# Patch spectra and way back in four 64x64 tiles of the PE array, heads on separate partition halves

**Profile.** How to read it: one execution, slowest core, us unless ns; L and a number is a source line. 1 busy time by engine, 2 the same in 40 slices (tenths; PEclk the granted TensorE clock), 3 DMA queues, 4 the chain that set the end, 5 groups by cost and what they waited for, 6 DMA issues and landing times.

```text
span 1668.5 us, 21365 instructions
## 1 busy us (share of the span) xinstructions
PE 1607.4 (96%) x7094; PEld 1289.8 (77%) x7094; DVE 1492.5 (89%) x1113; ACT 1227.5 (74%) x975; POOL 18.8 (1%) x26
## 2 busy tenths in 40 slices
PE   2999999999999999999998999999999999999888
PEld 1777777777777777777776888888888888888676
DVE  6999889889889889898888999999999999999757
ACT  4978778877887887888766777777777777788521
POOL 0000000000000000000000000000000000000021
PEclk9999999999999999999998999999999999999979
DMA  6898988888888988989886999999999999999500
GB/s 263 330 335 325 339 325 332 329 328 329 329 331 326 339 322 335 329 326 334 326 331 233 376 376 377 376 377 375 384 377 376 377 372 375 422 385 382 222 1 26
DMA packets 75266, 544.42 MB, mean 326 GB/s; under 512 B 8370, under 2 KB 8499, under 8 KB 9396
## 3 DMA queue, kind: packets, MB, share of 16 engines
q1 hardware_dynamic: 74964, 542.96, 85.7%
q10 hardware_dynamic: 288, 1.28, 0.2%
HBM read 543.15 MB, written 1.05 MB: 326 GB/s over the span
## 4 chain that ended last, share of the span: by engine, by line
PE 94%; DVE 3%; ACT 1%; issue 1%; DMA 1%; POOL 0%; SPq 0%; DVEq 0%; ACTq 0%; POOLq 0%
PE bank L924 28%; PE bank L926 28%; PE bank L925 28%; PE bank L943 2%; PE bank L954 2%; PE bank L949 2%; PE bank L959 2%; PE bank L1091 1%; PE bank L990 1%; DVE w_lo L645 1%; PE bank L1047 1%; PE bank L1119 1%; DMA store<-in_x 1%; PE bank L1054 1%; ACT w_hi L361 0%
## 5 line engine op out<-in xcount | busy, mean ns | idle before, releaser
L645 DVE TENSOR_TENSOR w_lo<-arena,w_hi 128x2048 fp32r<-128x2048 f32 x512 | 1153.1, 2285 | 102.1 <-ACT w_hi L361 101.9
L361 ACT ACTIVATE w_hi<-arena 128x2048 fp32r<-128x2048 f32 x512 | 965.4, 1909 | 126.8 <-PE bank L926 117.4
L924 PE MATMUL bank<-w_hi,x_hi 128*128 128x512 f32 x1536 | 644.6, 420 | 4.6 <-DVE w_lo L645 2.7
L926 PE MATMUL bank<-w_hi,x_lo 128*128 128x512 f32 x1536 | 601.3, 391 | 0.0
L925 PE MATMUL bank<-w_lo,x_hi 128*128 128x512 f32 x1536 | 599.9, 391 | 0.0
L924 PEld LDWEIGHTS bank<-w_hi,x_hi 128*128 128x128 f32 x1536 | 288.8, 188 | 85.0 <-DVE w_lo L645 17.2
L925 PEld LDWEIGHTS bank<-w_lo,x_hi 128*128 128x128 f32 x1536 | 289.0, 188 | 79.4 <-issue 23.1
L926 PEld LDWEIGHTS bank<-w_hi,x_lo 128*128 128x128 f32 x1536 | 288.6, 188 | 62.4
L924 PE MATMUL bank<-w_hi,o_hi 128*128 128x512 f32 x512 | 205.0, 400 | 10.8 <-DVE w_lo L645 10.8
L926 PE MATMUL bank<-w_hi,o_lo 128*128 128x512 f32 x512 | 201.9, 394 | 0.0
L925 PE MATMUL bank<-w_lo,o_hi 128*128 128x512 f32 x512 | 201.4, 393 | 0.0
(11 more groups left out here) (141 smaller groups left out, 823.5 us busy)
## 6 DMA issues: line engine op xcount, KB each, us to landing
arena<-in_L_conv_Wq SPq DMA_DIRECT2D x128, 1024.0 KB, 4.8
arena<-in_L_conv_Wk SPq DMA_DIRECT2D x128, 1024.0 KB, 4.8
arena<-in_L_conv_Wv SPq DMA_DIRECT2D x128, 1024.0 KB, 4.8
arena<-in_L_conv_Wo SPq DMA_DIRECT2D x128, 1024.0 KB, 4.8
store<-in_L_conv_kernel SPq DMA_DIRECT2D x1, 2048.0 KB, 14.7
store<-in_end_const SPq DMA_DIRECT2D x1, 1556.0 KB
store<-in_x SPq DMA_DIRECT2D x2, 512.0 KB, 7.2
store<-in_L_conv_bo ACTq DMA_DIRECT2D x1, 1024.0 KB, 9.1
```

The lines of the kernel that those rows point to most:

```text
L361: s_.activation(w_hi[:, g, :], ring[:, slot, :], ACT.Copy).then_inc(hi_done, 1)
L645: v.tensor_tensor(w_lo[:, slot, :], ring[:, slot, :], w_hi[:, g, :].bitcast(f32), ALU.subtract).then_inc(lo_done, 1)
L924: t_.matmul(acc, a_hi, hi, start=start, stop=False)
L926: last = t_.matmul(acc, a_lo, hi, start=False, stop=stop)
```

**Starting point.**

| | before |
|---|---|
| median of 3 runs | 1670.88 us (1667.03 to 1675.39) |
| the profiled execution | 1670.29 us, span 1668.5 us |
| PE busy | 1607.4 us (96%) |
| VectorE busy | 1492.5 us (89%) |
| ScalarE busy | 1227.5 us (74%) |
| granted PE clock, mean | 0.988 |
| chain that ended last | PE 94%, VectorE 3%, ScalarE 1%, DMA 1% |
| HBM read | 543.15 MB, 326 GB/s over the span |

**Task.**

```python
# x: (2, 64, 64, 32); DIM = 32, HEADS = 8, patches of P = 8 by 8 pixels, 2*8*8 = 128 patches
xn = _ln(gn(x)) * scale + bias
q = proj_heads(xn, Wq, bq)                  # 128 patches x 2048 features, by 2048 x (32*64*8) weights
k = proj_heads(xn, Wk, bk)                  # the same size
v = proj_heads(xn, Wv, bv)
q_fft = jnp.fft.rfft2(_x_to_patch(q))       # over the 8x8 pixels of each patch, for each head and each of the 32 dims
k_fft = jnp.fft.rfft2(_x_to_patch(k))
out = jnp.fft.irfft2(q_fft * k_fft, s=(P, P))
out = _ln(_patch_to_x(out)) * scale2 + bias2      # over the 32 dims
y = patch_conv(v * out, Wo, bo) + x
x = x + y
x = x + gelu(spectral_conv(gn(x)) + gn(x) @ conv_w + conv_b)
```

**Change tried.** The two heads of a pair now lie on separate halves of the partitions (head h on 64h to 64h+63, pixels within), in `row_buf`, in the weights of o and in the biases. Each 128x128x512 fp32 matmul of a spectrum becomes four of 64x64x256, each on its own quarter of the PE array: rows by head, columns by half of the data. The way back becomes eight such matmuls, because its input is now two products (`prod_re`, `prod_im`), which the array sums in PSUM with two matrices; the third VectorE operation of the product and the two copies `k_swap` of ScalarE are gone. ScalarE copies the spectrum of q whole and then swapped in four pieces of 32 partitions (five operations in place of four). The spectra of q and of k now share two banks of PSUM, so the spectrum of k also waits until q's was copied and q's until the product was made. TensorE's waits for all three steps are placed ahead of the last matmul of the block before them.

```diff
-            def product(e):
+            def product_re(e):
+                dve.wait_ge(k_spec_mm, e + 1)
                 dve.wait_ge(q_spec_ready, e + 1)
                 need(dve, back_mm, e)
-                dve.wait_ge(k_swapped, e + 1)
-                v.tensor_tensor(prod_re[:, :], bank[K_SPEC][:, :], q_spec[:, :], ALU.mult)
-                v.tensor_tensor(prod_im[:, :], k_swap[:, :], q_swap[:, :], ALU.mult).then_inc(cross_ready, 1)
-                dve.wait_ge(cross_ready, e + 1)
-                v.tensor_tensor(prod_re[:, :], prod_re[:, :], prod_im[:, :], ALU.add).then_inc(prod_ready, 1)
+                v.tensor_tensor(halves(prod_re[:, :]), k_modes, halves(q_spec[:, :]), ALU.mult)
+
+            def product_im(e):
+                v.tensor_tensor(halves(prod_im[:, :]), k_modes, halves(q_swap[:, :]), ALU.mult).then_inc(prod_ready, 1)
...
-            def q_spectrum(d, part):
-                q = bank[Q_SPEC]
-                if part == 0:
-                    act.wait_ge(q_spec_mm, d + 1)
-                    need(act, prod_ready, d)
-                    s_.activation(q_spec[0:64, :], q[0:64, :], ACT.Copy)
-                    s_.activation(q_spec[64:128, :], q[0:64, :], ACT.Copy)
-                if part == 1:
-                    s_.activation(q_swap[0:64, :], q[64:128, :], ACT.Copy, scale=im_sign[64:128, :])
-                if part == 2:
-                    s_.activation(q_swap[64:128, :], q[64:128, :], ACT.Copy).then_inc(q_spec_ready, 1)
-
-            def swap_k(e):
-                act.wait_ge(k_spec_mm, e + 1)
-                s_.activation(k_swap[0:64, :], bank[K_SPEC][64:128, :], ACT.Copy)
-                s_.activation(k_swap[64:128, :], bank[K_SPEC][0:64, :], ACT.Copy).then_inc(k_swapped, 1)
+            def q_spectrum(d):
+                act.wait_ge(q_spec_mm, d + 1)
+                need(act, prod_ready, d)
+                s_.activation(halves(q_spec[:, :]), q_modes, ACT.Copy)
+                for quarter in range(4):
+                    dst, other = 32 * quarter, 32 * (quarter ^ 1)
+                    last = s_.activation(halves(q_swap[dst:dst + 32, :]), q_modes[other:other + 32], ACT.Copy)
+                last.then_inc(q_spec_ready, 1)
...
-            def blocks(tile, u, places):
+            def blocks(tile, u, places, waits=None):
...
                     t_.matmul(acc, a_hi, hi, start=start, stop=False)
                     t_.matmul(acc, a_hi, lo, start=False, stop=False)
+                    if waits and k == SUB - 1:
+                        waits()
                     last = t_.matmul(acc, a_lo, hi, start=False, stop=stop)
...
+            def spectrum(modes):
+                for h in range(2):
+                    rows = slice(64 * h, 64 * h + 64)
+                    for half in range(2):
+                        last = t_.matmul(modes[64 * half:64 * half + 64, h, :], fwd[rows], col_buf[rows, bass.ts(half, 256)],
+                                         start=True, stop=True)
+                return last
+
+            def q_spectrum_waits(d):
                 pe.wait_ge(col_ready, 2 * d + 1)
                 need(pe, q_spec_ready, d)
-                t_.matmul(bank[Q_SPEC][:, :], fwd, col_buf[:, :], start=True, stop=True).then_inc(q_spec_mm, 1)
+                need(pe, prod_ready, d)
+
+            def q_spectrum(d):
+                spectrum(q_modes).then_inc(q_spec_mm, 1)
+
+            def k_spectrum_waits(e):
+                pe.wait_ge(col_ready, 2 * e + 2)
+                pe.wait_ge(q_spec_ready, e + 1)
+                need(pe, prod_ready, e)
 
             def k_spectrum(e):
-                pe.wait_ge(col_ready, 2 * e + 2)
-                need(pe, prod_ready, e)
-                t_.matmul(bank[K_SPEC][:, :], fwd, col_buf[:, :], start=True, stop=True).then_inc(k_spec_mm, 1)
-
-            def back(e):
+                spectrum(k_modes).then_inc(k_spec_mm, 1)
+
+            def back_waits(e):
                 pe.wait_ge(prod_ready, e + 1)
                 need(pe, y_ready, e)
-                t_.matmul(bank[BACK][:, :], inv, prod_re[:, :], start=True, stop=True).then_inc(back_mm, 1)
+
+            def back(e):
+                for prod, mat, first in ((prod_re, inv_re, True), (prod_im, inv_im, False)):
+                    for half in range(2):
+                        rows = slice(64 * half, 64 * half + 64)
+                        for h in range(2):
+                            last = t_.matmul(back_y[64 * h:64 * h + 64, half, :], mat[rows], prod[rows, bass.ts(h, 256)],
+                                             start=first, stop=not first)
+                last.then_inc(back_mm, 1)
```

More of the change, by code:

```diff
@@ L45 @@
 K_AT = 24
-SMALL = 3 * DIM * CH + 2 + 2 * DIM + 1
+SMALL = 3 * DIM * CH + 2 + 2 * DIM
 def dft_constants():
@@ L60, in dft_constants @@
     ang = lambda uv: 2 * np.pi * ((uv[0] * pi + uv[1] * pj) % P) / P
-    fwd, inv = (np.zeros((PIX, PIX)) for _ in range(2))
+    fwd, inv_re, inv_im = (np.zeros((PIX, PIX)) for _ in range(3))
     half, singles = PIX // 2, len(own) // 2
[L63 to L66, removed]
+    for i, uv in enumerate(own):
+        r = i // singles * half + i % singles
+        fwd[:, r] = np.cos(ang(uv))
+        inv_re[r] = np.cos(ang(uv)) / PIX
     for i, uv in enumerate(pair):
@@ L69, in dft_constants @@
         fwd[:, r], fwd[:, half + r] = np.cos(ang(uv)), -np.sin(ang(uv))
[L70 to L82, removed]
+        inv_re[r], inv_re[half + r] = 2 * np.cos(ang(uv)) / PIX, -2 * np.cos(ang(uv)) / PIX
+        inv_im[r] = inv_im[half + r] = -2 * np.sin(ang(uv)) / PIX
+    both = lambda a: np.tile(a, (HP, 1))
+    start = [both(fwd), both(inv_re), both(inv_im), eye, batch_sum]
     gh, gw = np.divmod(np.arange(PIX), P)
@@ L147, in program @@
         x_lo = sb("x_lo", [128, KC, TOK], f32r)
-        k_swap_at = -(-nc.sbuf_base // 32) * 32
-        k_swap = sb("k_swap", [128, M])
-        o_hi = nc.alloc_sbuf_tensor_at("o_hi", [128, M], f32r, offset=k_swap_at)
+        o_hi = sb("o_hi", [128, M], f32r)
         o_lo = nc.alloc_sbuf_tensor_at("o_lo", [128, M], f32r, offset=q_swap_at)
@@ L159, in program @@
         sum_sq = sb("sum_sq", [128, M])
-        const = sb("const", [128, 4, 128])
+        const = sb("const", [128, 3 * PIX + 2 * 128])
         small = sb("small", [128, SMALL])
@@ L163, in program @@
         ln1_col = small[:, 3 * DIM * CH:3 * DIM * CH + 2]
-        ln2_row = small[:, 3 * DIM * CH + 2:SMALL - 1].rearrange("p (n d) -> p n d", n=2)
-        im_sign = small[:, SMALL - 1:SMALL]
+        ln2_row = small[:, 3 * DIM * CH + 2:].rearrange("p (n d) -> p n d", n=2)
         stat = sb("stat", [128, 256])
-        bank = [ctx.enter_context(nc.psum_tensor(f"bank{i}", [128, 512], f32)) for i in range(8)]
-        fwd, inv, ident, batch_mean = (const[:, i, :] for i in range(4))
-        Q_ACC, K_ACC, COL, Q_SPEC, K_SPEC, BACK, SQ = (0, 1, 2, 3, 4, 6, 7)
+        Q_ACC, K_ACC, COL, SPEC, BACK, SQ = (0, 1, 2, 3, 5, 7)
+        banks = ctx.enter_context(nc.psum_tensor("bank", [128, 8, 512], f32))
+        bank = [banks[:, i, :] for i in range(8)]
+        q_modes, k_modes = (banks[:, SPEC:SPEC + 2, 256 * i:256 * i + 256] for i in range(2))
+        back_y = banks[:, BACK:BACK + 2, 0:256]
+        halves = lambda a: a.rearrange("p (h n) -> p h n", h=2)
+        fwd, inv_re, inv_im = (const[:, bass.ts(i, PIX)] for i in range(3))
+        ident, batch_mean = (const[:, 3 * PIX + 128 * i:3 * PIX + 128 * i + 128] for i in range(2))
         Y0 = 4
@@ L252, in program @@
         q_spec_mm, q_spec_ready, k_spec_mm = sem("q_spec_mm"), sem("q_spec_ready"), sem("k_spec_mm")
-        k_swapped, cross_ready, prod_ready = sem("k_swapped"), sem("cross_ready"), sem("prod_ready")
-        back_mm, y_ready = sem("back_mm"), sem("y_ready")
+        prod_ready, back_mm, y_ready = sem("prod_ready"), sem("back_mm"), sem("y_ready")
         sq_ready, sums_ready = sem("sq_ready"), sem("sums_ready")
@@ L305, in _ @@
                 sp.dma_start(xt[:, h * FEAT // 2:(h + 1) * FEAT // 2], x[:, h * FEAT // 2:(h + 1) * FEAT // 2]).then_inc(x_in[h], 16)
-            sp.dma_start(const[:, :, :], start_const.rearrange("p (a b) -> p a b", a=4)).then_inc(const_in, 16)
+            sp.dma_start(const[:, :], start_const).then_inc(const_in, 16)
             qk(0)
@@ L387, in _ @@
                 s_.activation(x_hi[:, 4 * g:4 * g + 4, :].rearrange("p a b -> p (a b)"), x_at, ACT.Copy).then_inc(x_split, 1)
-            to_chunks = lambda buf: buf[:, :].rearrange("t (j p h) -> t p j h", j=CH, p=PIX)
+            to_chunks = lambda buf: buf[:, :].rearrange("t (j h p) -> t p j h", j=CH, h=HP)
             from_tile = lambda n: bank[n][:, :].rearrange("t (p j h) -> t p j h", p=PIX, j=CH)
@@ L443, in qk @@
                     if g == 2 and before:
-                        for part in range(3):
-                            q_spectrum(d - 1, part)
+                        q_spectrum(d - 1)
                         row_k(d - 1)
@@ L451, in qk @@
```

(56 more changed lines are left out.)

**Predicted.** PE was taken to bound the first stage: 4.1 us for each d after the change against 2.6 before, 1.5 us more, 48 us over 32 values of d, nothing for shape changes; predicted 1716 us, range 1645 to 1765.

**Effect.** The edit hardly moved the run time (+0.2%).

The changed kernel took 1672.9 us, the median of 20 runs (1671.54 to 1679.14), against 1670.66 us for the kernel before (20 runs, 1666.71 to 1675.39): a ratio of 1.002, with a 95% interval of 1.0012 to 1.0029. By this ratio it is 0.2% slower (the two medians differ by 2.2 us), where 1716 us were forecast.

What follows compares the result with a forecast made beforehand.

Steps and rivals of the forecast that it cites:

- The bound: First stage: PE is busy 25.00 of 25 us at full clock, so only its time for two spectra and one way back counts.
- If matmuls start in order, the second record of a tile holds back the next tile.: Tiled spectra and way back: only neighbouring tiles overlap, 1.08 us for four matmuls, 1.94 for eight; 48 us more over 32.
- the change of shape: Six changes of the PE array's shape for each d: nothing taken in the sum; drains of 0.17 us could add up to 32 us.
- The rival that the prediction named: Spectra and way back: different tiles start together, 0.9 us less for each d, ending at 1643 us, or near 1670 with drains.

**Why the prediction was wrong.**

**The bound was right.** It said that PE's time alone counts in the first stage, and that the removed VectorE operation, the copies and the moved waits lie off the path. VectorE's busy time fell by 23 us and no time came of it. With the array shape alone undone, the kernel took 1692.0 us, 19 more, near the 20 that the matmuls' start-to-start times give, and its first stage was 26.8 us longer than before the change, which the one additional matmul of 0.86 us for each d explains alone: the layout, the copies and the waits together cost and gained nothing; with the second product left out of the way back it took 1659.2, 14 less, as two steps of 0.216 us over 32 values of d give. The moved waits were not tried alone.

**The step that failed: "If matmuls start in order, the second record of a tile holds back the next tile."** Each tiled fp32 matmul is two passes of 0.216 us, and the prediction let only one tile run ahead of the other: 1.08 us of streaming for a spectrum and 1.94 for the way back. In the trace all four tiles start their first passes together and then their second ones: 0.43 us and 0.86. Repeating a spectrum's four matmuls in the same visit added 0.43 us, and even with the program's order set tile by tile the way back was only 0.02 us longer. This was worth (0.65 x 2 + 1.08) x 32 = 76 us on the forecast.

**The second miss: nothing was taken for the change of shape.** A visit to the 64x64 tiles, from wide matmuls into the shape and back, costs 0.36 us beyond its streaming: 0.79 - 0.43 for a spectrum, 1.23 - 0.87 for the way back. With four more such matmuls for each d on constant data, in a visit of their own that waits for nothing, that visit took the same 1.25 us from start to start, and lengthened the first stage by 25.8 us, where four more matmuls inside an existing visit lengthened it by 12.9. The same spectra and way back as whole-array fp32 matmuls, at the same places and behind the same waits, paid nothing beyond their streaming: 0.87 us for one, 1.72 for two in a row. Three visits for each d make 0.36 x 3 x 32 = 35 us. The prediction had named up to 32 us for it, from the 0.17 us by which a matmul's record outlasts the distance to the next start, six times for each d, and left it out of the sum. That this comes near 35 us is in part luck: of a visit's 0.36 us, 0.09 stand ahead of its first tiled matmul (0.32 us from start to start where a plain step has 0.23) and 0.11 behind the first wide one (0.34), so they are not two equal pauses of 0.17. The Trainium skill (TensorEngine Tiling (Array Packing), Key Properties) says that changing the tiling mode drains the engine, and that different tiles can load weights and multiply in parallel. The trace agrees with both: the weight loads sit idle for 0.35 and 0.39 us at the two changes of a visit, which costs 0.36 us, and the eight records of a spectrum lie within 0.66 us.

**The main cause of the outcome.** The change trades streaming for changes of shape at nearly even terms. For each d, streaming falls from 2.61 to 1.73 us, because four tiles halve it and the second product doubles the way back again. The three visits add 1.08 us. The net is 0.2 us, 6.4 us over 32, and the first stage is 6.6 us longer between its first and last way back (794.3 us against 787.7). The rival that the prediction named, tiles that run together and pay for drains, "near 1670", had the right mechanism. By its own terms it ends at 1643 + 32 = 1675 us, as the forecast's terms give 1719 and not 1716.

**Why 2.2 us and not 6.6.** Part of it came back behind the first stage, where the granted clock was higher. In the profiled executions the last 75 to 78 us ran at 0.93 in place of 0.87, and from the last wide matmul on it took 3.3 us less; the second stage with the changeover to it took 1.8 us less, and 23 to 24 us near its end ran at 0.85 in place of 0.79. At an equal mean clock the kernels differ by about 5 us: at 0.988 the kernel before took 1669.9 to 1672.1 us (nine runs, of those made beside the experiments) and the changed one 1676.0 to 1676.4 (three); at 0.991, 1666.7 and 1666.9 against 1671.5 to 1673.9. The mean clock doesn't explain every run: at 0.990 one of each kernel took 1673.3 and 1679.1 us. The changed kernel was granted 0.991 or 0.992 in most of its runs. Why it was granted more isn't settled, and no run here changed the clock alone; that the kernels ended within 2.2 us is in this part luck.

**What to carry to other kernels.**

Small fp32 matmuls on separate quarters of the PE array do run together, but every excursion from wide matmuls into the tiled shape and back has a fixed price, here 0.36 us. Count excursions, not matmuls: a visit that replaces 0.87 us of work by 0.43 gains 0.08, and by these numbers a second such job in the same visit would gain its whole 0.43 (an estimate: no run here put two useful jobs into one visit). Work moved onto the bounding engine to relieve one that has slack (here the sum of two products, 0.43 us for each d) comes off the gain in full.

**What the runs showed of the hardware.**

- The array didn't keep the program's order between tiles. With the way back written so that `prod_re` and `prod_im` alternate on each tile in turn, the first passes of all four tiles started within 0.05 us, and every pass of `prod_re` ahead of any of `prod_im`. The Trainium skill (TensorE: Matmul & The Clock Gate, Part 3, The mechanism) has matmuls start and end strictly in program order; for these two-pass fp32 matmuls on separate tiles the measurement differs, and it decides.
- Writing `row_buf` with its two heads 64 elements apart in place of side by side took ScalarE 1.11 us a copy, where it was 0.64, for the same 128x512 elements. It lay off the path: TensorE's matmuls waited 0.2 us for these copies in the whole run. The two profiles' lines, the kernel before first:

```profile
L397 ACT ACTIVATE row_buf<-bank x64: 617/638/657, 50.4 to 853.9; 128x512 f32<-128x512 f32 x64
```

```profile
L390 ACT ACTIVATE row_buf<-bank x64: 1086/1111/1129, 50.2 to 860.1; 128x512 f32<-128x512 f32 x64
```

- Two runs of one kernel can differ by 5 us along with the mean granted clock: the kernel before took 1666.7 us at a mean of 0.991 and 1671.9 at 0.988. In its profiled execution the clock was at full from 60 to 860 us and from 960 to 1560, and below it at the changeover and near the end. A change of 0.3% on this kernel has to be read at equal clock, or from start to start in the stage concerned.
